# Two norms and the input projection of layer 1 in one block, by halves of the tokens, with their weights loaded during layer 0's experts

**Trace summary.** How to read it: one execution, slowest core, us unless ns; L and a number is a source line. 1 busy time by engine, 2 the same in 40 slices (tenths; PEclk the granted TensorE clock), 3 DMA queues, 4 the chain that set the end, 5 groups by cost and what they waited for, 6 DMA issues and landing times. The chain is left out here.

```text
span 861.2 us, 15630 instructions
## 1 busy us (share of the span) xinstructions
PE 765.8 (89%) x5228; PEld 658.2 (76%) x5228; DVE 550.9 (64%) x1288; ACT 378.0 (44%) x808; POOL 372.5 (43%) x373
## 2 busy tenths in 40 slices
PE   5899999999999999999798669990898976999996
PEld 3679889999999898999798427670486855888885
DVE  4577777777777777774675767748527744544444
ACT  4556656666666666656442122320623242222221
POOL 1576777777777777774000022102201321545331
PEclk9999999999999999999999769996797966999999
DMA  8100000000000000000201729932001001211201
GB/s 313 55 11 11 10 9 9 9 9 9 8 1 9 9 9 9 2 1 1 81 26 45 225 75 282 288 117 94 1 1 68 1 1 38 53 54 43 61 9 49
DMA packets 23705, 45.32 MB, mean 53 GB/s; under 512 B 4208, under 2 KB 15856, under 8 KB 23024
## 3 DMA queue, kind: packets, MB, share of 16 engines
q1 hardware_dynamic: 22896, 42.68, 15.5%
q0 software_dynamic: 768, 2.10, 0.9%
HBM read 42.67 MB, written 2.10 MB: 52 GB/s over the span
## 5 line engine op out<-in xcount | busy, mean ns | idle before, releaser
L604 PE MATMUL o_ps<-wv_t,ckv 128*128 128x128 f32 x1152 | 152.3, 277 | 4.8 <-DVE outT L660 4.8
L604 PEld LDWEIGHTS o_ps<-wv_t,ckv 128*128 128x128 f32 x1152 | 138.5, 192 | 11.1 <-issue 10.5
L748 POOL TENSOR_SCALAR wide<-wide,rinv 128x128 f32<-128x128 f32 (+7 forms) x128 | 96.1, 751 | 100.2 <-DVE rinv L645 99.9
L705 ACT ACTIVATE wide<-s_ps,nmax 128x128 f32<-128x128 f32 (+7 forms) x128 | 95.0, 742 | 50.4 <-DVE nmax L652 50.0
L652 DVE CUSTOM_DVE_ANT_0 s_ps<-s_ps,mask_w 128x128 f32<-128x128 f32 (+7 forms) x128 | 96.8, 756 | 12.9 <-PE s_ps L581 10.2
L729 POOL TENSOR_TENSOR ckvT<-tok_T 128x512 f32<-128x512 f32 x64 | 82.6, 1291 | 9.2 <-DVE tok_T L633 9.2
L594 PE MATMUL t_ps<-ident,wide 128*128 128x128 f32 x576 | 83.9, 273 | 1.8 <-POOL wide L748 1.7
L739 POOL TENSOR_TENSOR qk_lo<-ckvT,qk_hi 128x512 fp32r<-128x512 f32 x64 | 82.1, 1285 | 6.6 <-ACT qk_hi L671 6.6
L692 ACT ACTIVATE wv_t<-t_ps 128x512 f32<-128x512 f32 (+3 forms) x128 | 66.0, 515 | 39.3 <-PE t_ps L594 37.9
L594 PEld LDWEIGHTS t_ps<-ident,wide 128*128 128x128 f32 x576 | 69.2, 140 | 12.6 <-POOL wide L748 3.1
L581 PE MATMUL s_ps<-qk_hi 128*128 128x256 f32 (+2 forms) x192 | 76.2, 397 | 1.2 <-ACT wo L710 0.7
(11 more groups left out here) (329 smaller groups left out, 1882.1 us busy)
## 6 DMA issues: line engine op xcount, KB each, us to landing
e_up<-in_w_up SPq DMA_DIRECT2D x16, 768.0 KB, 5.4
e_dn<-in_w_dn SPq DMA_DIRECT2D x16, 384.0 KB, 6.4
wu<-in_w_up SPq DMA_DIRECT2D x14, 320.0 KB, 3.0
w_qk<-in_wq_split SPq DMA_DIRECT2D x16, 128.0 KB, 2.2
wo<-in_wo_p SPq DMA_DIRECT2D x1, 2048.0 KB, 13.1
wd<-in_w_dn SPq DMA_DIRECT2D x14, 128.0 KB, 2.1
outT<-in_L_wmod SPq DMA_DIRECT2D x3, 512.0 KB, 6.1
wide<-in_wmod_p SPq DMA_DIRECT2D x1, 1536.0 KB, 6.2
```

Of the source, the lines that this page charges most:

```text
L604: mm = pe.matmul(o_ps[:, 0:P], ckv[:, kb, :], probsT[tv % 2][:, kb, :], start=(kb == 0), stop=(kb == tv))
L705: act.activation(out, view, ACT.Exp, bias=nmax[:, i % 4:i % 4 + 1], scale=-1.0, accum_out=rowsum[:, i % 4:i % 4 + 1]).then_inc(exp_done, 1)
L748: pool.tensor_scalar(p, p, rinv[:, t1 % 4:t1 % 4 + 1], 1.0, ALU.mult, ALU.mult).then_inc(norm_done, 1)
```

**Timings so far.**

| | us |
|---|---|
| median of 3 runs | 863.77 |
| profiled execution | 862.98 |
| its span | 861.2 |
| mean granted TensorE clock | 0.938 |
| PE busy | 765.8 (89%) |
| DVE busy | 550.9 (64%) |
| ACT busy | 378.0 (44%) |

**Computes.**

```python
# layer 0, second half
h = _layernorm(x, axis=-1) * (1 + cb) + sb
x = x + gb * _L0_ffn_ref(h, ...)            # 64 experts, top 8, capacity 32, silu(x w1) * (x v1), w2
# layer 1, first half: sa, ca, ga from the modulation
h = _layernorm(x, axis=-1) * (1 + ca) + sa
x = x + ga * _L1_attn_ref(h, ...)

def _L1_attn_ref(x, ln_gamma, ln_beta, expand, project, pos_mult):   # 4 x 256 rows in, read as (1, 1024, 256) here
    qk_dim, expand_dim, v_dim = 32, 512, 256
    attn_mask = jnp.where(causal, jax.nn.softplus(pos_mult) * rel, -jnp.inf)
    h = (x - mu) * jax.lax.rsqrt(var + 1e-05) * ln_gamma + ln_beta
    fused = jnp.einsum('bsd,ed->bse', h, expand)
    query, key_ = fused[..., :qk_dim], fused[..., qk_dim:2 * qk_dim]
    linear = fused[..., 2 * qk_dim:2 * qk_dim + expand_dim]
    pre_gelu = fused[..., 2 * qk_dim + expand_dim:]
    geglu = linear * jax.nn.gelu(pre_gelu, approximate=False)
    geglu_local, value = geglu[..., :expand_dim - v_dim], geglu[..., expand_dim - v_dim:]
    scores = jnp.einsum('bqd,bkd->bqk', query, key_) * scale + attn_mask
    attn = jnp.einsum('bqk,bkd->bqd', jax.nn.softmax(scores, axis=-1), value)
    out = jnp.einsum('bse,de->bsd', jnp.concatenate([geglu_local, attn], axis=-1), project)
    return x + out
```

**Modification.** Layer 1's two norms and its projection become one block. Its work is laid out by halves of the tokens (tiles 0 to 3, tiles 4 to 7): the products of the first half are issued before the norms of the second half are finished. The q and k products now use split operands as the others do. The projection's weights, the bias table, and gamma and beta (now as columns, from memory) are loaded at the end of layer 0's expert loads and kept in buffers of their own; the weights are split in four parts at the start of the new block. The slope's exponential and logarithm are taken at the end of the experts' block, which then sets the square root's table. In the expert steps the first selection product goes behind the up products on TensorE, and the map that is made from it goes behind the gate on VectorE.

The diff, cut to its core (what `project1` held before stands above):

```diff
--- before.py
+++ after.py
@@ norm_tiles @@
-def norm_tiles(nc, tag, sems, x, scale, shift, h, mv, eps_col, hT=None, ident=None, loads=None, next_stats=None):
...
@@ experts0 @@
-def experts0(nc, src, load, norm_sems, stats, mv, h_rows, place, info, slot_c, own, posT, mod1, gate, x_res):
+def experts0(nc, src, load, pw, norm_sems, stats, mv, h_rows, place, info, slot_c, own, posT, mod1, gate, x_res, eps_col):
...
             def _(sp):
                 for b in range(load.RING, NSB):
                     load(sp, b, b % load.RING)
+                pw.load(sp)
...
                         wait_pos(pe, glu_done, b)
-                        select(b, 0)
                         for k in range(KD):
                             for e in range(EPB):
                                 mm = pe.matmul(up_ps[e * C0:(e + 1) * C0, 0:2 * F0], rows_x[b % 2][:, k, e * C0:(e + 1) * C0],
                                                w_up[b % 4][:, e, k, :], start=(k == 0), stop=(k == KD - 1), skip_group_check=True)
                         mm.then_inc(up_ready, 1)
+                        select(b, 0)
...
                         act.activation(y_hi[b % 2][:], y_ps[:, 0:D], ACT.Copy, scale=wcol[:, b - 2:b - 1]).then_inc(hi_done, 1)
+                pw.slope_log(act, eps_col)
...
                     if real(b):
-                        map_back(b, 0)
                         dve.wait_ge(sil_done, b + 1)
                         wait_pos(dve, turned, b + AHEAD)
                         dve.tensor_tensor(glu[b % 2][:], sil[b % 2][:], up_ps[:, F0:2 * F0], ALU.mult).then_inc(glu_done, 1)
+                        map_back(b, 0)
...
+                pw.slope_parts(dve)
                 finish_modulation(dve, mod1.rearrange("p (a b d) -> p a b d", a=2, b=3), gneg, gsign, mod_step)
...
@@ the new class, and project1 @@
+class ProjectWeights1:
+    def __init__(self, nc, ctx, src):
+        def sb(name, shape, dt=F32):
+            return ctx.enter_context(nc.sbuf_tensor(name, shape, dt))
+        self.src = src
+        cols = 6 * QK1 + 2 * EXP1
+        self.w = sb("expand", [P, KD, cols])
+        self.hi, self.lo = sb("expand_hi", [P, KD, cols], F32R), sb("expand_lo", [P, KD, cols], F32R)
+        self.pm, self.bias, self.ln_cols = sb("pm", [P, 1]), sb("bias", [P, T]), sb("ln_cols", [P, 2, KD])
+        self.pos_e, self.pos_l, self.pos_s = sb("pos_e", [P, 2]), sb("pos_l", [P, 1]), sb("pos_s", [P, 2])
+        self.table_set = sb("w1p_table_set", [P, 1])
+        self.w_loaded, self.rest_loaded, self.hi_done, self.lo_done, self.pos_abs, self.pos_ln, self.pos_step = (
+            nc.alloc_semaphore("w1p_" + n) for n in ("w_loaded", "rest_loaded", "hi_done", "lo_done", "pos_abs", "pos_ln", "pos_step"))
+    def load(self, sp):
+        sp.dma_start(self.pm[:], self.src["pos_mult"].to_broadcast([P, 1])).then_inc(self.rest_loaded, 16)
+        sp.dma_start(self.ln_cols[:], self.src["ln_cols"]).then_inc(self.rest_loaded, 16)
+        sp.dma_start(self.bias[:], self.src["rel"]).then_inc(self.rest_loaded, 16)
+        sp.dma_start(self.w[:], self.src["expand_t"]).then_inc(self.w_loaded, 16)
+    def slope_parts(self, dve):
+        dve.wait_ge(self.rest_loaded, 48)
+        dve.scalar_tensor_tensor(self.pos_e[:, 0:1], self.pm[:], -1.0, self.pm[:], ALU.mult, ALU.min).then_inc(self.pos_abs, 1)
+        dve.tensor_scalar(self.pos_s[:, 0:1], self.pm[:], 0.0, None, ALU.max).then_inc(self.pos_step, 1)
+    def slope_log(self, act, eps_col):
+        act.wait_ge(self.pos_abs, 1)
+        act.activation(self.pos_e[:, 1:2], self.pos_e[:, 0:1], ACT.Exp).then_inc(self.pos_ln, 1)
+        act.wait_ge(self.pos_ln, 1)
+        act.activation(self.pos_l[:], self.pos_e[:, 1:2], ACT.Ln, bias=1.0).then_inc(self.pos_ln, 1)
+        act.activation(self.table_set[:], eps_col[:], ACT.Sqrt)
+    def part(self, n):
+        k, half = n // 2, n % 2
+        cols = self.w.shape[2] // 2
+        return k, slice(half * cols, (half + 1) * cols)
+def project1(nc, norm_sems, x_res, scale, shift, stats, mv, eps_col, ident, pw, hm, qT, kT, value, catT, mask_b):
+    VAL, PRE = 6 * QK1 + EXP1 - D, EXP1
+    LIN = 6 * QK1
+    HT = NT // 2
...
+        def turn_bank(t, k):
+            return ps[4 + k] if t % 2 else ps[6 + k]
+        def qk_bank(j, c):
+            return ps[4 * c + j]
+        def v_bank(t):
+            return ps[2 + t] if t < HT else ps[t - HT]
+        def l_banks(c, n):
+            return (ps[2 * n], ps[2 * n + 1]) if c == 0 else (ps[4 + 2 * n], ps[5 + 2 * n])
+            @block.vector
+            def _(dve):
+                def shifted(t):
+                    if t >= 6:
+                        dve.wait_ge(hm_done, t - 5)
+                    dve.scalar_tensor_tensor(z[t % 6][:], x_res[:, t, :], mv[:, t, 0:1], scale, ALU.subtract, ALU.mult).then_inc(z_done, 1)
+                def normed(t):
+                    dve.wait_ge(z_done, t + 1)
+                    dve.scalar_tensor_tensor(hm[:, t, :], z[t % 6][:], rstd2[:, t:t + 1], shift, ALU.mult, ALU.add).then_inc(hm_done, 1)
+                    dve.wait_ge(hm_done, t + 1)
+                    tile_stats(dve, norm_sems, norm3, hm[:, t, :], stats, mv2, t)
...
+                def fold(t):
+                    dve.wait_ge(turned, t + 1)
+                    dve.tensor_scalar(hT[:, 1, t * P:(t + 1) * P], turn_bank(t, 1)[:, 0:P], pw.ln_cols[:, 0, 1:2], pw.ln_cols[:, 1, 1:2],
+                                      ALU.mult, ALU.add).then_inc(fold1_done, 1)
+                def low(c):
+                    dve.wait_ge(h_hi_done, c + 1)
+                    dve.tensor_tensor(h_lo[:, :, half(c)], hT[:, :, half(c)], h_hi[:, :, half(c)], ALU.subtract).then_inc(h_lo_done, 1)
...
+                dve.wait_ge(pw.rest_loaded, 48)
+                for t in range(4):
+                    shifted(t)
+                dve.wait_ge(std2_done, 1)
+                dve.reciprocal(rstd2[:], std2[:]).then_inc(rstd2_done, 1)
+                dve.wait_ge(rstd2_done, 1)
+                normed(0)
+                normed(1)
+                normed(2)
+                factors(0)
+                normed(3)
+                shifted(4)
+                factors(1)
+                shifted(5)
+                fold(0)
+                fold(1)
+                normed(4)
+                fold(2)
+                fold(3)
+                normed(5)
+                low(0)
+                factors(2)
+                shifted(6)
+                normed(6)
+                shifted(7)
+                normed(7)
+                fold(4)
+                factors(3)
+                fold(5)
+                qk_rest(0)
+                fold(6)
+                fold(7)
+                low(1)
+                values(0)
...
+                linears(0)
+                qk_rest(1)
+                values(1)
+                linears(1)
...
+                def scaled(g):
+                    act.wait_ge(nmr3_done, g + 1)
+                    for t in (2 * g, 2 * g + 1):
+                        if t >= 4:
+                            act.wait_ge(turned, t - 3)
+                        act.activation(xhat[t % 4][:], hm[:, t, :], ACT.Identity, scale=rstd3[:, t:t + 1],
+                                       bias=nmr3[:, t:t + 1]).then_inc(xhat_done, 1)
+                def fold(t):
+                    act.wait_ge(turned, t + 1)
+                    act.activation(hT[:, 0, t * P:(t + 1) * P], turn_bank(t, 0)[:, 0:P], ACT.Identity, scale=pw.ln_cols[:, 0, 0:1],
+                                   bias=pw.ln_cols[:, 1, 0:1]).then_inc(fold0_done, 1)
+                def high(c):
+                    act.wait_ge(fold0_done, HT * (c + 1))
+                    act.wait_ge(fold1_done, HT * (c + 1))
+                    act.activation(h_hi[:, :, half(c)], hT[:, :, half(c)], ACT.Copy).then_inc(h_hi_done, 1)
...
+                act.activation(std2[:], mv[:, :, 1], ACT.Sqrt, bias=eps_col[:]).then_inc(std2_done, 1)
+                act.wait_ge(pw.rest_loaded, 48)
+                act.wait_ge(pw.w_loaded, 16)
+                for n in range(4):
+                    k, cols = pw.part(n)
+                    act.activation(pw.hi[:, k, cols], pw.w[:, k, cols], ACT.Copy).then_inc(pw.hi_done, 1)
+                deviation(0)
+                deviation(1)
+                scaled(0)
+                scaled(1)
+                for t in range(4):
+                    fold(t)
+                high(0)
+                deviation(2)
+                scaled(2)
+                deviation(3)
+                fold(4)
+                fold(5)
+                scaled(3)
+                qk_high(0)
+                fold(6)
+                fold(7)
+                high(1)
+                value_gates(0)
+                linear_gates(0)
+                qk_high(1)
+                value_gates(1)
+                linear_gates(1)
+            @block.gpsimd
+            def _(pool):
+                for n in range(4):
+                    k, cols = pw.part(n)
```

(180 more changed lines are left out.)

52 lines of the change are left out of this document (1 added, 51 removed).

**Estimate beforehand.** After dense experts, a chain of small steps left TensorE idle for 20.29 us. First product at 603 plus 34 us gives about 637, not 645: 8 to 9 us saved, plus 0.5 in the experts; 854.5 us, 8 in 10 between 850.0 and 859.5.

**After the run.** Change in run time: -0.92%.

The changed kernel took 856.89 us, the median of 8 runs (853.70 to 860.43), against 864.65 us before in the same comparison (8 runs, 863.39 to 866.98). The ratio is 0.9908, with a 95% interval of 0.9883 to 0.9933: 7.8 us less, between 5.8 and 10.1 us.

What follows compares the result with a forecast made beforehand.

Steps and rivals of the forecast that it cites:

- the new block: Layer 1's norms and projection: split products end at about 637 us instead of about 645, saving 8 to 9 us.
- the new order in the expert steps: Experts: selection behind the up products leaves TensorE's path to the gate; loads set most of the stage, so 0.5 us.
- the tail of the sum: Layer 1's projection: from the first split product at 603 us, 34 us of products and waits, to about 637.
- the half clock: Start of layer 1's split products: running at half the granted clock at first adds 2 us.
- Late transposes: Layer 1's projection on TensorE: transposes that come late add 2 us.
- waits for the second half: Layer 1's projection: TensorE's waits for the folds of the second half of the tokens add 2 us.
- the start of the first product: Layer 1's projection: the first half's chain alone puts its first product at about 603 us, not 610.85.
- splitting the weights: Layer 1's norms: projection weights have arrived by then, and their splitting lies under the norms.
- the sum of the chain: Layer 1's first half: four shifts (0.4 us each), six norms with statistics (1.05 each), factors, folds, high (1.0) and low part (1.15).
- The other side: Layer 1's second half: TensorE waits at each tile, clock 0.5 throughout, about 870 us; slower by over 0.5%: chance 0.04.

**Why the prediction was right, and which two of its terms were mis-sized.**

The kernel was forecast at 854.5 us, with 850.0 to 859.5 as its range, and took 856.89 us, 7.8 us less than the 864.65 us before. The way to the gain was the forecast one; that the sum of it came this close is partly luck, because two terms were wrong and on opposite sides. From the new block 8 to 9 us were expected, and 4.6 us came of it in the traces (5.9 us when it was put in alone); from the new order in the expert steps 0.5 us were expected, and 2.5 us came.

**The main cause: the norms of the second half of the tokens run under the products of the first half.** With the same single block but all tiles normed, turned and split before the first product, the kernel took 864.59 us, as much as before (864.64). In the traces the stretch from the first shift of layer 1's norms to the attention's first score product was 55.6 us before, 51.0 after, and 57.7 without the halves. So the overlap is worth 6.6 us of that stretch: the first product starts 9.1 us sooner (16.5 us behind the first shift, not 25.6), and from there to the score product it takes 2.4 us more (34.5, not 32.1).

Without the halves the one block took 2.0 us more than the three before it. Its products were not the reason: from the first of them to the score product it took 32.1 us with the 24 split products of q and k, where the plain ones and all that followed took 34.9 before (610.85 to 645.76). The chain up to the first product was: 25.6 us, where it was 20.7 before. 3.3 us of that are VectorE's operations that GpSimd's subtraction made longer, as shown below, with the same lengths in that kernel; the splitting of the turned rows, which ran beside the plain products before, is now part of the chain. By an estimate from these numbers (57.7 less 3.3, beside 55.6) one block without halves and without the subtraction would have taken about 1 us less than the three blocks. No run shows that, nor a chain that is ordered for all eight tiles, nor the share of the block ends, the table load or the early weights alone.

**The mechanism and the tail of the sum were right.** The prediction put 34 us from the first split product to the attention; the trace shows 34.5 (606.92 to 641.41). Of its parts, the half clock was forecast at 2 us: most of the twelve q and k products of the first half start 0.43 us apart, the later ones of the block 0.23, and the twelve take 4.9 us where the full clock would need 12 x 0.235 = 2.8, so it cost 2.1. Late transposes were put at 2 us and cost about 1.0; waits for the second half were put at 2 us and cost 0.9.

**First wrong size: the start of the first product, forecast at 603 us, seen at 606.92.** Shifts, norms, folds and splits were added up tile by tile, and splitting the weights was taken to lie under the norms, at no cost. That step was wrong. It lay there in time, and VectorE paid for it. While GpSimd subtracts the weight parts (591.33 to 597.80 us), four shifts took 2.89 us in place of 1.67 and three norms took 1.45, 1.01 and 1.01 us in place of 0.48, 0.45 and 0.45: together 3.3 us. With GpSimd's subtraction left out and the low part written by ScalarE, these operations were short, the first product started 13.2 us behind the first shift instead of 16.5, and the kernel took 854.44 us, 2.4 us below the full change by the medians and 3.6 us by the trace of this stretch. So the sum of the chain was right to 0.3 us but for this (12.9 us from the first shift to the first product by the forecast, 590.1 to 603; 13.2 measured). What ran beside the chain was missing from the sum, and the busy time of each engine does not show it: a VectorE operation that is held up counts as busy. The Trainium skill, "SBUF — State Buffer", section "Who interferes with whom", says that a VectorE instruction with two SBUF inputs contends with a GpSimd instruction that reads SBUF, that the later one waits for the whole of the other, and that a VectorE instruction with at most one SBUF input, outside its two-port modes, does not contend. The trace agrees: the norms, which read two tensors, end 1.61 us apart, the pace of GpSimd's subtractions (1.62 us), and the last long one ends 0.29 us behind the last subtraction, while the statistics, which read one, stay at 0.43 us.

**Second wrong size: the expert order, forecast at 0.5 us, measured at 2.5.** The prediction held that loads set that stage, so that only its last steps could gain. Put alone into the kernel before, the new order gave 862.13 us against 864.64 (ratio 0.9969, interval 0.9954 to 0.9985). Loads do set the pace from the fifth step on (DMA share 0.93 before, 51 us from the first to the last load that waits for one of the ring's four buffers, with and without the change). But the first four steps find their weights loaded. They are set by TensorE and VectorE: the first three start 3.3 to 3.7 us apart instead of 4.6 when the up products and the gate go first, the fourth starts 9.9 us behind the first instead of 14.5, and so the first waiting load is issued 16.4 us into the stage instead of 19.6. Everything behind it moves with it. The stage is 2.5 us shorter in the changed kernel too.

**The sum.** With 0.5 replaced by 2.5 and 3.3 given back to GpSimd, the forecast gain of 8.5 to 9.5 us becomes 7.2 to 8.2, a sum made with the result known; the medians show 7.8, the traces 2.5 + 4.6 + 1.2 = 8.3 behind the unchanged part. The 1.2 us in the attention and the experts behind it were not followed up; the traces of the other kernels have 213.7 to 215.2 us for that part, so it is within what it varies by. The profiled pair differs by 5.6 us only, as the unchanged code ahead of the experts took 2.8 us more in the profiled execution of the changed kernel, and 2.7 of these fall in one stage that starts at a granted clock of 0.5 there and at the full clock before.

**The other side** was a clock of 0.5 throughout the block, for about 870 us. TensorE waited once behind the first product at 606.92 us, for 0.89 us; from about 611.6 the wide products start 0.23 us apart in place of 0.43, and the granted clock is 1.00 from 620 to 640 us. The longest of the 8 runs took 860.43 us.

**What to carry to other kernels.**

A chain of small steps between two dense stages gained here by being cut into halves, so that the dense engine starts on the first half (6.6 us); one block without the halves gained nothing. Before work is hidden beside a chain on VectorE, see whether it runs on GpSimd, and whether the operations of the chain read two tensors from SBUF: 6.5 us of subtraction cost the chain 3.3 us here, and copies of the same parts on ScalarE cost it nothing. A stage that its loads set still has a first part that they do not: what freed the first buffer of the ring 3.2 us sooner moved the whole stream, for 2.5 us.

**What the runs showed of the hardware that was not expected.**

- VectorE's two-tensor operations beside a GpSimd subtraction were held to its pace: 256 columns took 1.01 to 1.45 us instead of 0.45 to 0.48, while the statistics of 256 columns stayed at 0.43 us.
- GpSimd paid as well: 608 columns took 1.64 us beside VectorE's norms; 2048 columns with VectorE idle took 4.54 us in the kernel before, from which 1.35 us is the estimate for 608.
- The same code, ahead of everything that the change touches, ran at a different granted clock from one profiled execution to the next. TensorE sat idle for 3.2 us in each before the first split product of layer 0's output projection. Before, the clock did not fall, and that product took 0.39 us; in the changed kernel it took 0.58 us:

```profile
424.93 0.39 PE L860 MATMUL wo_ps<-wo_hi,o_hi 128*128 128x256 f32 x1 [3.24 <-DVE o_lo L873]
```

```profile
424.37 0.58 PE L803 MATMUL wo_ps<-wo_hi,o_hi 128*128 128x256 f32 x1 [3.25 <-DVE o_lo L816]
```

From it to the routing's first transposes it took 44.9 us with a clock of 1.00 in the window from 420 to 430 us, 46.2 to 46.4 us with 0.83 (three executions), and 47.6 us with 0.68 or 0.69 (two). That is 2.7 us between the two traces compared above. The rest of the spread in where the experts begin (first one-hot product at 493.23 to 496.40 us) lies for the most part ahead of this stage and was not followed up.
